# Two counts for the change of piece size, and a late W1 split tile by tile, in a streamed three-layer network

## The edit

In the first late round, a transfer now waits for two counts: `x_checked` rounded up to whole pieces of three (all that ScalarE had to read of the old pieces is read), and `tiles_summed` without rounding. `w_hi_ready`, one count for all, becomes one semaphore per slot of the ring, with others for the late slots and for the first tile. In the late rounds `w_lo` is made in two subtractions of one tile each, the first of which tells TensorE.

```diff
             def free(r, e, n, had):
-                end = -(-(e + n) // had) * had
-                sp.wait_ge(tiles_summed[halves - 1], r * RING + (end + LEAD + 1 - RING))
+            def free(r, e, n):
+                sp.wait_ge(tiles_summed[halves - 1], r * RING + (e + n + LEAD + 1 - RING))
+
+            def free_of_early(e, n):
+                sp.wait_ge(x_checked, early * RING - RING + -(-(e + n) // T) * T)
+                sp.wait_ge(tiles_summed[halves - 1], early * RING - RING + (e + n + LEAD))
...
             for k in range(LATE_ROUNDS * late_slots - 1):
                 s = k % late_slots
-                free(early + k // late_slots, s * LATE_T, LATE_T, T if k < late_slots else LATE_T)
+                if k < late_slots:
+                    free_of_early(s * LATE_T, LATE_T)
+                else:
+                    free(early + k // late_slots, s * LATE_T, LATE_T)
                 sp.dma_start(entries(s * LATE_T, LATE_T), late_xw[k]).then_inc(late_landed[s], 16)
...
             # VectorE, a piece of three
-                dve.wait_ge(w_hi_ready, r * RING + (e + T + LEAD))
+                dve.wait_ge(w_hi_ready[s], r + 1)
...
             # VectorE, a late piece of two
                 round_x(e).then_inc(tiles_ready, 1)
                 round_x(e + 1)
-                dve.wait_ge(w_hi_ready, r * RING + (e + LATE_T + LEAD))
-                rest_of_w(e, LATE_T).then_inc(tiles_ready, 1)
+                dve.wait_ge(late_w_hi_ready[s], r + (1 - early))
+                rest_of_w(e, 1).then_inc(tiles_ready, 1)
+                rest_of_w(e + 1, 1)
...
             # ScalarE
-            def split_and_check(r, e, n, column):
-                nc.scalar.activation(w_of(w_hi, e, n), raw_w(e, n), ACT.Copy).then_inc(w_hi_ready, n)
+            def split_and_check(e, n, split, column):
+                nc.scalar.activation(w_of(w_hi, e, n), raw_w(e, n), ACT.Copy).then_inc(split, 1)
```

More of the change, by code:

```diff
@@ L90, in bass_three_layer_mlp @@
         tiles_ready = sem("tiles_ready")
-        w_hi_ready = sem("w_hi_ready")
+        first_w_hi_ready = sem("first_w_hi_ready")
+        w_hi_ready = [sem(f"w_hi_ready{s}") for s in range(slots)]
+        late_w_hi_ready = [sem(f"late_w_hi_ready{s}") for s in range(late_slots)]
         x_checked = sem("x_checked")
@@ L131, in _ @@
         def _(sp):
-            def free(r, e, n, had):
-                end = -(-(e + n) // had) * had
-                sp.wait_ge(tiles_summed[halves - 1], r * RING + (end + LEAD + 1 - RING))
+            def free(r, e, n):
[3 more added lines that the diff above has]
+                sp.wait_ge(tiles_summed[halves - 1], early * RING - RING + (e + n + LEAD))
             def load(r, s):
@@ L150, in _ @@
                 for s in range(slots):
-                    free(r, s * T, T, T)
+                    free(r, s * T, T)
                     load(r, s)
@@ L154, in _ @@
                 s = k % late_slots
-                free(early + k // late_slots, s * LATE_T, LATE_T, T if k < late_slots else LATE_T)
+                if k < late_slots:
+                    free_of_early(s * LATE_T, LATE_T)
+                else:
+                    free(early + k // late_slots, s * LATE_T, LATE_T)
                 sp.dma_start(entries(s * LATE_T, LATE_T), late_xw[k]).then_inc(late_landed[s], 16)
-            free(rounds - 1, RING - LATE_T, LATE_T, LATE_T)
+            free(rounds - 1, RING - LATE_T, LATE_T)
             sp.dma_start(raw[:, (RING - LATE_T) * XW:RING * XW - H1],
@@ L276, in take_late @@
                 round_x(e + 1)
-                dve.wait_ge(w_hi_ready, r * RING + (e + LATE_T + LEAD))
-                rest_of_w(e, LATE_T).then_inc(tiles_ready, 1)
-            dve.wait_ge(w_hi_ready, LEAD)
+                dve.wait_ge(late_w_hi_ready[s], r + (1 - early))
+                rest_of_w(e, 1).then_inc(tiles_ready, 1)
+                rest_of_w(e + 1, 1)
+            dve.wait_ge(first_w_hi_ready, 1)
             nc.vector.tensor_tensor(w_lo[:, (RING - LEAD) * H1:], first_w, w_hi[:, (RING - LEAD) * H1:].bitcast(F32),
@@ L327, in take @@
                 act.wait_ge(landed[s], r * 16 + 16)
-                split_and_check(r, s * T, T, r * slots + s)
+                split_and_check(s * T, T, w_hi_ready[s], r * slots + s)
             def take_late(r, s):
                 act.wait_ge(late_landed[s], r * 16 + 16 * (1 - early))
-                split_and_check(r, s * LATE_T, LATE_T, r * late_slots + (s - early * (late_slots - slots)))
+                split_and_check(s * LATE_T, LATE_T, late_w_hi_ready[s],
+                                r * late_slots + (s - early * (late_slots - slots)))
             def upper_halves(summed, n):
@@ L340, in _ @@
             act.wait_ge(head_landed, 16)
-            nc.scalar.activation(w_hi[:, (RING - LEAD) * H1:], first_w, ACT.Copy).then_inc(w_hi_ready, LEAD)
+            nc.scalar.activation(w_hi[:, (RING - LEAD) * H1:], first_w, ACT.Copy).then_inc(first_w_hi_ready, 1)
             with act.Fori(0, early) as r:
```

## The computation

```python
# x (512, 12288), W1 (256, 12288), W2 (32, 256), Wout (1, 32), all float32; x holds zeros and ones
h1 = relu(x @ W1.T + b1)
h2 = relu(h1 @ W2.T + b2)
out = h2 @ Wout.T + bout
```

## Where the time went without the edit

| what | value |
|---|---|
| median of three runs | 102.04 us (102.04 to 102.06) |
| the profiled execution's own time | 101.99 us |
| its span in the profile | 100.2 us |
| TensorE, ScalarE, VectorE busy | 96%, 78%, 70% |
| chain that ended last: matmuls of L199 | 89.03 us, from 6.63 to 95.67 us |
| granted clock of TensorE | 1.00 throughout |
| from HBM | 37.79 MB, 377 GB/s over the span |
| subtraction of L257: one tile, two tiles | 0.43 us, 0.69 us |
| SyncE's waits ahead of L156 (late pieces), for TensorE | 15.8 us in 9 waits |

### Its profile

The page is one execution under the profiler, slowest core; times in us unless marked ns, Lnnn a source line. Parts: engine busy times, 40 slices in busy tenths (PEclk is TensorE's granted clock), DMA queues, the critical chain, the costliest instruction groups (busy, mean ns, idle before and its releaser), DMA issues.

```text
span 100.2 us, 1532 instructions
## 1 busy us (share of the span) xinstructions
PE 96.1 (96%) x416; PEld 69.0 (69%) x416; DVE 70.3 (70%) x163; ACT 78.0 (78%) x113; POOL 0.2 (0%) x4
## 2 busy tenths in 40 slices
PE   5999999999999999999999999999999999999971
PEld 1337766777777777777777777777778888777730
DVE  1147767887777777787777777778787678678741
ACT  5158878988888888898888888889898989989820
POOL 0000000000000000000000000000000000000000
PEclk9999999999999999999999999999999999999999
DMA  2999999999999999999999999999999999999000
GB/s 47 414 435 427 419 427 419 419 423 434 416 416 419 434 434 412 419 419 416 438 430 412 423 416 445 412 423 413 334 407 419 415 424 429 424 410 359 5 3 7
DMA packets 5483, 37.82 MB, mean 377 GB/s; under 512 B 740, under 2 KB 744, under 8 KB 2536
## 3 DMA queue, kind: packets, MB, share of 16 engines
q1 hardware_dynamic: 5480, 37.79, 91.5%
HBM read 37.79 MB, written 0.00 MB: 377 GB/s over the span
## 4 chain that ended last, share of the span: by engine, by line
PE 90%; DMA 5%; DVE 1%; ACT 1%; issue 0%; SPq 0%; ACTq 0%
PE h_ps L199 89%; DMA landing<-xw 5%; PE h_ps L210 1%; ACT h L337 1%; DVE x_r L254 0%; SPq L142 0%; PE y_ps L217 0%; DVE h L299 0%; DVE y L303 0%; ACTq L336 0%
## 5 line engine op out<-in xcount | busy, mean ns | idle before, releaser
L199 PE MATMUL h_ps<-x_r,w_lo 128*128 128x512 f32 x192 | 76.0, 396 | 0.1
L199 PE MATMUL h_ps<-x_r,w_hi 128*128 128x512 f32 x192 | 75.4, 393 | 0.0
L254 DVE CAST x_r<-landing 128x512 fp32r<-128x512 f32 x96 | 37.6, 423 | 17.6 <-DMA landing<-xw 12.7
L199 PEld LDWEIGHTS h_ps<-x_r,w_lo 128*128 128x128 f32 x192 | 36.0, 187 | 18.6 <-DVE w_lo L257 7.6
L323 ACT ACTIVATE low_copy<-landing 128x1536 bf16<-128x1536 uint16 (+1 forms) x36 | 47.7, 1325 | 0.0
L321 ACT ACTIVATE w_hi<-landing 128x768 fp32r<-128x768 f32 (+1 forms) x36 | 28.0, 777 | 15.2 <-DMA landing<-xw 13.0
L199 PEld LDWEIGHTS h_ps<-x_r,w_hi 128*128 128x128 f32 x192 | 36.1, 188 | 4.7
L257 DVE TENSOR_TENSOR w_lo<-landing,w_hi 128x512 fp32r<-128x512 f32 (+1 forms) x60 | 35.0, 583 | 4.2 <-ACT w_hi L321 4.2
L323 ACT ACTIVATION_READ_ACCUMULATOR low_copy<-landing x36 | 6.7, 187 | 0.0
L190 PE MATMUL h_ps<-zeros 128*128 128x512 bf16 x10 | 4.5, 634 | 0.0
L190 PEld LDWEIGHTS h_ps<-zeros 128*128 128x128 bf16 x10 | 1.5, 151 | 2.8 <-issue 2.8
(11 more groups left out here) (13 smaller groups left out, 2.0 us busy)
## 6 DMA issues: line engine op xcount, KB each, us to landing
landing<-xw SPq DMA_DIRECT2D x23, 1152.0 KB, 5.5
landing<-late_xw SPq DMA_DIRECT2D x11, 768.0 KB, 5.9
landing<-xw SPq DMA_DIRECT2D x1, 896.0 KB, 4.9
landing<-late_xw SPq DMA_DIRECT2D x1, 640.0 KB, 6.4
landing<-xw SPq DMA_DIRECT2D x1, 384.0 KB, 3.2
held<-consts SPq DMA_DIRECT2D x1, 36.0 KB, 6.2
out<-y SPq DMA_DIRECT2D x1, 2.0 KB
```

Of the source, the lines that this page charges most:

```text
L199: last = nc.tensor.matmul(h1_ps[:, m, :], w[:, at + m * P:at + (m + 1) * P], x, start=False, stop=False, skip_group_check=True)
L254: return nc.vector.tensor_copy(x_of(x_r, e), raw_x(e))
```

## On the chip

The kernel needs nearly the same time, 0.39% less.

The kernel after takes 101.67 us (median of 13 runs, 101.45 to 104.38), before 102.04 us (13 runs). The ratio is 0.9961, 95% interval 0.9948 to 0.9974: 0.40 us faster, between 0.27 and 0.53 us. Ratios and intervals here leave out the executions that took over 1.5% longer than the fastest of the same kernel (two of the 13 after, three of the 13 before). The profiled execution took 101.64 us, its span is 99.8 us (100.2 before). The change was forecast to give 0.20 us, so the direction was right and the gain twice as large.

What follows compares the result with a forecast made beforehand. Transfers pace TensorE up to the change of size; later it runs at its own pace except for w_lo waits worth at most 0.26 us. Taking 0.20 us: 102.04 - 0.20 = 101.84 us, range 101.65 to 102.08.

Steps and rivals of the forecast that it cites:

- The transfers starve at the change of size: First late round: rounded-up waits issue six transfers late; the new wait issues them 0.9 to 2.8 us earlier, closing the hole.
- TensorE can use at most 0.26 us of it: From 84.56 to 95.49 us, 47 TensorE steps take 10.93 us against 10.67 at its own pace; at most 0.26 us to win.
- Only 0.20 us is taken: TensorE's last 10 steps have no wait and run at 0.229 us, so the gain was taken as 0.20 us.
- The slot semaphores are worth nothing by themselves: Semaphores for the high parts: per-slot ones rise at the same moments as the common count, so they gain nothing by themselves.
- The split of the late subtraction helps to remove the waits: Late rounds: first low part told after 0.43 us, not 0.69; twelve extra subtractions fit VectorE's 0.47 us idle per piece.
- The strongest way to the other side: Earlier transfers delay the last early piece 0.45 us, 0.2 us absorbed, end about 102.3 us; slower by over 0.2%: 0.11.

## Afterwards

### Why the prediction was right in direction and too small

The main cause is the earlier issue of the late transfers. With that part alone the kernel took 0.9948 of the time before (0.9929 to 0.9967). The whole change took 0.9961 (0.9948 to 0.9974), 0.40 us less; the two are not told apart, so no time shows that the other two parts add to it. In the trace of the whole change TensorE ends 0.38 us earlier: 0.27 us from the late rounds, in which it no longer waits for w_lo, 0.07 us from a ScalarE that starts sooner, and 0.04 us from when the last early piece landed, which is within chance (over seven of the eight profiles it differs by up to 0.28 us; the eighth, with a span of 103.7 us, is left out).

- *The transfers starve at the change of size, since the old wait rounds up, and the new one closes the hole by about 0.45 us.* Right in the effect: from 71 to 72 us the rate rose from 258 to 418 GB/s, and the third late piece was taken up 0.49 us sooner, 0.45 us counted from the last early piece. The reason is incomplete. Beside the rounding the new count asks for one tile less throughout: the third and the sixth late transfer, to which the rounding added nothing, were issued 1.32 and 1.33 us sooner. And the first late piece, on which 0.35 us of lost landing was read, had no wait for a landing before the change; the 0.35 us shows at the second piece.
- *TensorE can use at most 0.26 us of it, between 84.56 and 95.49 us.* Right: its 47 steps there went from 10.93 to 10.66 us, 0.27 us.
- *Only 0.20 us is taken, since the last ten steps ran at 0.229 us without a wait.* This step failed in its size. Ten steps that are slower by 0.002 us each would take 0.02 us off the 0.26 us, not 0.06 us. After the change TensorE kept 0.227 us a step to the end, the last ten steps took 2.27 us and not 2.29 us, and the late stretch gave 0.27 us.
- *The slot semaphores are worth nothing by themselves, since they rise at the same moments.* This step failed in its mechanism: what counts is by how much the semaphore is raised, not when. Raised by 3 or 2, the old semaphore forced the wait for the landing into an instruction of its own on ScalarE, 36 in all, and w_hi of every piece began 0.06 us late. With the semaphores alone changed the kernel took 0.9984 (0.9968 to 1.0000); with one common semaphore raised by 1 the offset vanished too (0.9992, 0.9974 to 1.0009). In the trace of the whole change it is 0.07 us that the forecast put at nothing. With the 0.07 us that the late stretch gave more than forecast and the 0.04 us of chance, this is the difference between 0.20 us and the 0.38 us of the trace.
- *The split of the late subtraction helps to remove the waits, and its twelve instructions fit into VectorE's idle time.* The idle time was there, and yet the split alone (the late subtraction in two of one tile, nothing else changed) made the kernel slower, 1.0041 (1.0022 to 1.0060). With it an 8 KB packet of instructions was fetched at 86 us, among the transfers, and a landing came 0.77 us late. With the transfers early and the split, but the old count, it was the same: fetch at 85 us, landing 0.98 us late, 1.0025 (1.0013 to 1.0037). With the slot semaphores as well, which take 28 register instructions out of what VectorE executes, the fetch came at 95 us, with the transfers over, and the change ended at 0.9961. So the semaphores, priced at nothing, make the split harmless. That they do it through VectorE's shorter code is inferred: over the eight kernels this packet comes at 85 or 86 us where VectorE executes 244 instructions, at 95.70 to 96.14 us where it executes 216 or 232, and at 99.87 us or later where it executes 204.
- *The strongest way to the other side: earlier transfers slow the last early pieces.* It did not come: the last early piece was taken up at 70.48 us before, at 70.44 us after and at 70.36 us with the transfers alone.

What stays open: that the packet at 85 or 86 us causes the late landing is argued from their going together, in both kernels that have it there and in none of the six others; no run changed the length of the code alone, and none had the split with the common semaphore raised by 1. Nor is it shown how 0.34 us on one DMA engine grows into 0.77 to 0.98 us at the landing, while in the kernel with the split alone the queues go on moving 418 GB/s, nor how much of the earlier issue is due to the rounding and how much to the one tile less. The transfers alone measured better than the late stretch of their trace accounts for (0.31 us, 0.997), and whether the split is worth anything once the other two parts are in was not resolved (without it 0.9976, 0.9964 to 0.9987).

### What to carry to other kernels

Where a stream changes its piece size, compare what each wait asks for with what the transfer really needs: a count that asks for more than that can starve the queue for a moment, and the gain is bounded by how far the engine behind lags its own pace afterwards. Raise a semaphore by one for each event, also where the count of tiles looks handier (here the other way cost 0.06 us a piece on ScalarE, though its worth in the whole time was not clear of the noise), and look whether two engines that wait for the same landing start together. Where all 16 DMA engines are busy, look when the instruction packets come: here twelve more instructions on VectorE went with a late landing, as long as the old count was in place. And test each part of a change alone: one part gave the gain here, and another by itself was a loss.

### What the runs showed of the hardware

- With an instruction fetch of 8 KB among saturated transfers (DMA share over 1.00) a landing came 0.77 us late in one kernel and 0.98 us in another, and the two ended 0.41% and 0.25% slower than the kernel before. In the six kernels whose fetches came after the transfers every late piece from the fourth on was taken up 1.87 to 1.90 us after the one before (the last one sooner). The Trainium skill, page "Runtime: NRT & Kernel Launch", section "Instruction fetch mechanics", calls the cost of crossing a block of instructions mostly hidden. By that rule the fetch would have cost little here; the measurement decides, and TensorE stood 0.93 and 0.77 us behind that landing. The Trainium skill, page "DMA: Bandwidth & Descriptors", section "Why a DMA increments its semaphore by 16 and not by 1", says that the engines of a transfer finish independently and that only the full 16 means that all data has landed, so a landing waits for the slowest of them; the traces here do not tell the engines apart.
- An activation of ScalarE that waits for a register's value and raises a semaphore by 3 or 2 was two instructions (39 EVENT_SEMAPHORE instructions against 3), and started 0.06 us later than one that raises by 1.
- At the full granted clock (1.00) TensorE's own pace was 0.227 us a matmul of 512 columns; when it met a wait once in each piece it was 0.232 to 0.236 us.
